# Routing the first three batches of a mixture of experts inside the attention before it, with the attention's loop written out

**Trace summary.** The page is one execution under the profiler, slowest core; times in us unless marked ns, Lnnn a source line. Parts: engine busy times, 40 slices in busy tenths (PEclk is TensorE's granted clock), DMA queues, the critical chain, the costliest instruction groups (busy, mean ns, idle before and its releaser), DMA issues. The chain is left out here.

```text
span 1879.9 us, 31318 instructions
## 1 busy us (share of the span) xinstructions
PE 1473.5 (78%) x10605; PEld 1041.0 (55%) x10605; DVE 1054.8 (56%) x3062; ACT 835.7 (44%) x1841; POOL 368.2 (20%) x555
## 2 busy tenths in 40 slices
PE   2878896898899899779999999868865337864298
PEld 0445453565566666566666666658862216742177
DVE  3656663887777766435455555453127874256733
ACT  1456663565665665345656555514541113321110
POOL 1222221533323323000000000034042310011030
PEclk8799997899999999899999999959986658875589
DMA  4242211100000000050000000015643000020110
GB/s 123 60 141 75 72 39 79 41 21 1 21 21 21 21 12 11 1 164 1 1 0 0 0 0 0 0 49 170 179 142 135 0 1 1 0 67 0 34 35 23
DMA packets 61949, 82.90 MB, mean 44 GB/s; under 512 B 8278, under 2 KB 49408, under 8 KB 59904
## 3 DMA queue, kind: packets, MB, share of 16 engines
q1 hardware_dynamic: 59008, 75.50, 13.9%
q0 software_dynamic: 2816, 5.77, 1.0%
HBM read 55.83 MB, written 17.96 MB: 39 GB/s over the span
## 5 line engine op out<-in xcount | busy, mean ns | idle before, releaser
L1556 DVE TENSOR_REDUCE L0a_neg_max<-L0a_psA 128x1 f32<-128x512 f32 (+3 forms) x256 | 109.1, 484 | 77.0 <-PE L0a_psA L1384 75.7
L1355 ACT ACTIVATE arena<-L0a_psB 128x512 f32<-128x512 f32 (+1 forms) x192 | 90.8, 525 | 56.6 <-PE L0a_psB L1409 56.4
L2332 PE MATMUL L0f_psR<-arena,L0f_hT 128*128 128x512 f32 x192 | 104.4, 645 | 13.9 <-ACT L0f_hT L2206 11.1
L2146 POOL TENSOR_TENSOR L0f_qk<-L0f_qk,L0f_part 128x512 f32<-128x512 f32 x64 | 81.1, 1267 | 148.4 <-DVE L0f_part L2414 148.4
L1737 ACT ACTIVATE L1a_probs<-L1a_psS,L1a_neg_max 128x512 f32<-128x512 f32 (+3 forms) x128 | 67.1, 527 | 67.1 <-DVE L1a_neg_max L1938 67.1
L1381 PE MATMUL L0a_psA<-L0a_k_stack,L0a_q_stack 96*128 96x512 bf16 (+3 forms) x256 | 68.4, 319 | 33.0 <-DMA L0a_k_stack<-L0a_k_rows 22.7
L1898 DVE SCALAR_TENSOR_TENSOR L1a_look<-L1a_th_look,const_f 128x512 f32<-128x512 f32 x34 | 23.5, 692 | 124.0 <-ACT L1a_th_look L1728 124.0
L2403 DVE TENSOR_REDUCE L0f_norms<-L0f_squares 128x8 f32<-128x512 f32 x64 | 43.7, 683 | 73.8 <-ACT L0f_squares L2211 73.7
L1825 PE MATMUL L1a_psS<-L1a_xT,L1a_proj 128*128 128x512 f32 (+3 forms) x256 | 85.0, 454 | 0.0
L1722 ACT ACTIVATE L1a_proj<-L1a_psJ 128x512 f32<-128x512 f32 x136 | 82.0, 603 | 3.4 <-PE L1a_psJ L1796 2.1
L1405 PE MATMUL L0a_psB<-L0a_q_stack,L0a_k_stack 99*128 99x512 bf16 (+3 forms) x256 | 66.7, 313 | 17.8 <-ACT L0a_q_stack L1347 17.8
(11 more groups left out here) (522 smaller groups left out, 3972.3 us busy)
## 6 DMA issues: line engine op xcount, KB each, us to landing
arena<-in_L1f_up SPq DMA_DIRECT2D x53, 258.0 KB
arena<-in_L3f_gate_up SPq DMA_DIRECT2D x4, 1536.0 KB, 11.2
L0a_q_rows<-L0a_parts SPq DMA_DIRECT2D x36, 128.0 KB, 2.5
L0a_q_stack<-L0a_q_rows SPq DMA_DIRECT2D x48, 96.0 KB
L0a_k_stack<-L0a_k_rows SPq DMA_DIRECT2D x48, 96.0 KB
L0f_v_over<-L0f_v SPq DMA_DIRECT2D x8, 520.0 KB, 5.8
L1f_x_slot<-L1f_slots SPq DMA_DIRECT2D x53, 64.0 KB
L1f_slots_out<-L1f_y_slot SPq DMA_DIRECT2D x53, 64.0 KB
```

The source lines that it names most:

```text
L1355: act.activation(probs[:, n % PSLOTS, unit_at[u]:unit_at[u] + unit_width_t(u)], psB[:, u, 0:unit_width_t(u)], ACT.Exp).then_inc(probs_read ...
L1556: last = dve.tensor_reduce(neg_max[:, n % 2, i:i + 1], psA[:, m % 2, at:at + (i + 1) * P], AX, ALU.max, negate=True)
L2146: pool.tensor_tensor(at, at, part[:, n % 2, :], ALU.add).then_inc(added_swapped, 1)
L2332: last = pe.matmul(ps, hT[:, t * P:(t + 1) * P], w["wqkv"][:, l, "qkv".index(kind), :], start=True, stop=True)
```

**Timings so far.**

| what | before |
|---|---|
| median of three runs, us | 1887.04 |
| the profiled execution, us | 1882.0 |
| span of its trace, us | 1879.9 |
| PE busy, us (share) | 1473.5 (78%) |
| DVE busy, us (share) | 1054.8 (56%) |
| ACT busy, us (share) | 835.7 (44%) |
| POOL busy, us (share) | 368.2 (20%) |
| bytes moved by DMA, MB | 82.90 |

**Reference program.**

```python
x = x + _L1_attn_ref(_layernorm(x, axis=-1), L1_attn_w_qkv, L1_attn_w_out)
x = x + _L1_ffn_ref(_layernorm(x, axis=-1), L1_ffn_router_w, L1_ffn_router_b, L1_ffn_W1, L1_ffn_b1, L1_ffn_W2, L1_ffn_b2)
...
def _L1_ffn_ref(x, router_w, router_b, W1, b1, W2, b2):
    logits = jnp.einsum('bsd,de->bse', x, router_w) + router_b
    topk_scores, topk_idx = jax.lax.top_k(logits, TOP_K)
    topk_gates = jax.nn.softmax(topk_scores, axis=-1)
...
    def expert_step(acc, params):
        w1, bb1, w2, bb2, c = params
        h = jax.nn.relu(jnp.einsum('bsd,df->bsf', x, w1) + bb1)
        y = jnp.einsum('bsf,fd->bsd', h, w2) + bb2
        return (acc + y * c[..., None], None)
```

**Change tried.** The loops over batches in the attention become written-out code on all engines, and the work for the two heads past the end is left out. In batches 1, 2 and 3 of the attention the batch before is normalised and routed (statistics behind head 0, the normalised rows and their transposes behind head 1, logits behind head 2, the choice behind heads 6 and 7, or both in head 3 in the last batch). In the last batch the counts, rows and tables of batches 0 to 2 follow behind heads 3, 4 and 5, GpSimd scatters their 12 blocks (24 issues), and SyncE loads the first seven tiles, all inside the attention. The groups are now (0, 1, 2) and (3), 31 + 15 = 46 tiles, and the ring has seven places. Batch 3 is routed during the first tiles. The router's bias is added by VectorE when the logits are taken, not by a matmul. A class `Routing` holds the data and a class `Router` the steps; `choose`, `count`, `find_rows` and `find_experts` keep their arithmetic, but rows are found from a copy of the counts in SBUF.

```diff
...
-    RING, YR, GR = 4, 3, 2 * TB
...
+    YR, GR = 3, 2 * TB
+
+    NORM_AT, LOGITS_AT, COUNT_AT, ROWS_AT = 0, 1, 3, 3
+    WEIGH_AT = (6, 8)
+    BIAS_AT = 10
+    COMBINE_AFTER = 5
...
+                stored_to = 0
+                for n in range(RING, N):
+                    if TILES[n][1] == 0:
+                        sp.wait_ge(r.tables_ready, TILES[n][0])
+                    sp.wait_ge(h_ready, (n - RING + 1) * FC)
+                    m.load_weights_of(sp, n)
+                    m.load_tokens_of(sp, n)
+                    if n > RING:
+                        store(stored_to)
+                        stored_to += 1
+                for n in range(stored_to, N):
+                    store(n)
...
+                r.ln.root(pool, 0)
+                pool.wait_ge(r.ln.ready, TB)
+                pool.wait_ge(r.rows_ready, 1)
+                m.scatter(pool, NG - 1)
...
                 copy_slot(0)
                 for n in range(N):
                     if n + 1 < N:
                         copy_slot(n + 1)
                     rectify(n)
-                    for g in range(1, NG):
-                        if n == (1, LATE_GATES - 1)[g - 1]:
+                    if n == NORM_AT:
+                        r.copy_turned(act, 0)
+                    for g in range(NG):
+                        if n == WEIGH_AT[g] - 1:
                             exp_of_margin(g)
...
-                route(0)
-                count(0)
-                for b in range(1, B):
-                    route(b)
-                count(1)
                 turn_slot(0)
                 at = {}
                 for n in range(N + 1):
                     if n < N:
-                        g, i = TILES[n]
-                        if i == 0:
-                            pe.wait_ge(tables_ready, g + 1)
-                        at[n] = pe.value_load(down_from[0:1, n:n + 1], min_val=0, max_val=(E - 1) * FC * P)
+                        if TILES[n] == (NG - 1, 0):
+                            pe.wait_ge(r.tables_ready, 1)
+                        at[n] = pe.value_load(m.down_from[0:1, n:n + 1], min_val=0, max_val=(E - 1) * FC * P)
                     if n + 1 < N:
                         turn_slot(n + 1)
                     if n < N:
                         expand(n)
-                    if n == LATE_PLACES:
-                        count(NG - 1)
+                    if n == NORM_AT:
+                        r.turn(pe, 0, LAST_B)
+                    if n == LOGITS_AT:
+                        r.find_logits(pe, 0)
+                    if n == COUNT_AT:
+                        pe.wait_ge(r.logits_taken, 1)
+                        r.count(pe, NG - 1, 1)
                     if n >= 1:
                         contract(n - 1, at[n - 1])
...
-                statistics(0)
-                statistics(1)
-                normalise(0)
-                for b in range(2, B):
-                    statistics(b)
-                choose(0)
-                find_rows(0)
-                find_experts(0)
-                for b in range(1, B):
-                    normalise(b)
-                weigh(0)
-                choose(1)
-                find_rows(1)
-                find_experts(1)
+                r.ln.vector(dve, 0, r.x(LAST_B), lambda t: m.xn[:, LAST_B * TB + t, :])
                 for n in range(max(combining) + 1):
-                    if n == 2:
-                        weigh(1)
-                    if n == LATE_CHOICE:
-                        choose(NG - 1)
-                    if n == LATE_PLACES:
-                        find_rows(NG - 1)
-                        find_experts(NG - 1)
-                    if n == LATE_GATES:
-                        weigh(NG - 1)
+                    if n == LOGITS_AT:
+                        r.take_logits(dve, 0, LAST_B)
+                        for k in range(2):
+                            r.choose(dve, c, 0, LAST_B, k)
+                    if n == ROWS_AT:
+                        r.take_counts(dve, NG - 1)
+                        r.find_rows(dve, c, NG - 1)
+                        r.find_experts(dve, c, NG - 1)
+                    for g in range(NG):
+                        if n == WEIGH_AT[g]:
+                            weigh(g)
...
-MOE_GROUPS = ((0,), (1, 2), (3,))
+MOE_GROUPS = ((0, 1, 2), (3,))
...
+class Routing:
+
+
+    E, FC, RING = 8, 4, 7
+    UP = FC * P + FC
...
+    def load_weights_of(self, sp, n):
+
+        at = sp.value_load(self.up_from[0:1, n:n + 1], min_val=0, max_val=(self.E - 1) * self.UP)
+        sp.dma_start(self.up[:, n % self.RING, :],
+                     self.core.dram["L1f_up"][:, bass.ds(at, self.UP)]).then_inc(self.loaded[n % self.RING], 16)
+
+    def load_tokens_of(self, sp, n):
+
+        g, i = self.tiles[n]
+        if i == 0:
+            sp.wait_ge(self.scattered[g], 2 * 16 * len(self.tokens[g]))
+        sp.dma_start(self.x_slot[:, n % self.RING, :],
+                     self.slots[g][i * P:(i + 1) * P, :]).then_inc(self.loaded[n % self.RING], 16)
+
+    def scatter(self, pool, g):
+
+        for t in self.tokens[g]:
+            for k in range(2):
+                pool.indirect_dma_start(
+                    out=self.slots[g][:, :],
+                    out_offset=bass.IndirectOffsetOnAxis(ap=self.row_idx[:, k, t:t + 1], axis=0),
+                    in_=self.xn[:, t, :], in_offset=None).then_inc(self.scattered[g], 16)
...
+    def turn(self, pe, n, b):
+        for t in range(TB):
+            pe.wait_ge(self.ln.ready, n * TB + t + 1)
+            last = pe.transpose(self.psT[:, t * P:(t + 1) * P], self.m.xn[:, b * TB + t, :], self.core.ident)
+        last.then_inc(self.turned, 1)
+
+    def copy_turned(self, act, n):
+        act.wait_ge(self.turned, n + 1)
+        if n >= 1:
+            act.wait_ge(self.logits_done, n)
+        act.activation(self.m.xT[:, :], self.psT[:, :], ACT.Copy).then_inc(self.xt_ready, 1)
+
+    def find_logits(self, pe, n):
+        E = self.m.E
+        pe.wait_ge(self.xt_ready, n + 1)
+        for t in range(TB):
+            last = pe.matmul(self.psL[:, t * E:(t + 1) * E], self.m.xT[:, t * P:(t + 1) * P],
+                             self.m.w["router"][:, :], start=True, stop=True)
+        last.then_inc(self.logits_done, 1)
+
+    def take_logits(self, dve, n, b):
+        m, E = self.m, self.m.E
+        dve.wait_ge(self.logits_done, n + 1)
+        dve.tensor_tensor(m.logits[:, b * TB:(b + 1) * TB, :], self.psL[:, 0:TB * E].rearrange("p (t e) -> p t e", e=E),
+                          m.w["router_b"].unsqueeze(1).to_broadcast([P, TB, E]), ALU.add).then_inc(self.logits_taken, 1)
...
+    def take_counts(self, dve, g):
+        m, nt = self.m, len(self.m.tokens[g]) + 1
+        dve.wait_ge(self.counted, 1)
+        dve.tensor_copy(m.counts[:, 0:nt, :],
+                        self.psL[:, 0:nt * m.E].rearrange("p (t e) -> p t e", e=m.E)).then_inc(self.counts_taken, 1)
...
     LN_AT, TURN_AT = 3, 5
+
+    ROUTED = (None, (0, 1, 1, 2, 6, 7), (0, 1, 1, 2, 6, 7), (0, 1, 1, 2, 3, 3))
+    COUNT_AT = 3
...
+                m.zero_slots(sp)
                 load_parts(core, sp, "L2f", ("qkv", "out"))
+                sp.wait_ge(r.tables_ready, 1)
+                for n in range(m.RING):
+                    m.load_weights_of(sp, n)
+                for n in range(m.RING):
+                    m.load_tokens_of(sp, n)
 
             @block.gpsimd
             def _(pool):
                 ln.root(pool, 0)
-                with pool.Fori(0, B) as b:
-                    ln.root(pool, b + 1)
+                for b in range(B):
+                    if b >= 1:
+                        r.ln.root(pool, b - 1)
+                    if b + 1 < B:
+                        ln.root(pool, b + 1)
+                pool.wait_ge(r.ln.ready, (B - 1) * TB)
+                pool.wait_ge(r.rows_ready, 1)
+                pool.wait_ge(m.zeroed, 16 * m.zero_fills)
+                m.scatter(pool, 0)
...
-                with act.Fori(0, B) as b:
+                for b in range(B):
                     for h in range(H):
-                        sum_tanhs(b, h + 1)
+                        n = b * H + h
+                        if n + 1 < HEADS:
+                            sum_tanhs(b, h + 1)
...
+                    if b >= 1 and u == 0:
+                        if h == routing(b, 2) + 1:
+                            pe.wait_ge(r.xt_ready, b)
+                        if h == routing(b, 3) + 1:
+                            pe.wait_ge(r.logits_taken, b)
+                        if b == B - 1 and h == COUNT_AT + 1:
+                            pe.wait_ge(r.counts_taken, 1)
...
-                with pe.Fori(0, B) as b:
+                for b in range(B):
                     for h in range(H):
-                        look_sums(b, h + 1)
+                        n = b * H + h
+                        if n + 1 < HEADS:
+                            look_sums(b, h + 1)
                         scores(b, h)
-                        if h + 2 == H:
```

(153 more changed lines are left out.)

363 lines of the change are left out of this document (149 added, 214 removed).

**Forecast.** The prediction took TensorE to bound attention and tiles, with waits for token loads in the tiles, and nothing to bound the routing between, where TensorE waits. Its terms, -38 - 23 + 8 = -53 us, gave 1834 us, range 1817 to 1856.

**Effect.** Faster: a run takes 3.3% less time than it did.

The changed kernel takes 1826.58 us, the median of 4 runs (1819.61 to 1829.44), against 1886.78 us for the kernel before (4 runs). The ratio is 0.9672, 95% interval 0.9642 to 0.9702: 60.2 us less.

The account below looks back on a forecast made before the run.

Parts of the forecast that it names:

- The gap of 43 us: Between attention and first tile: 43 us of routing removed, 5 us left for handover and normalising batch 3, 38 us saved.
- The tiles' 130 us: Tile stage: 53 tiles in 130 us become 46 in 97, plus 5 for batch 3 and 5 for clock: 107, 23 saved.
- the busy share: In the tiles: with seven places the loads should hide, and a tile falls from 2.37 to 2.1 us (2.37 x 72.45 / 82).
- The return of the clock: At the start of the tiles: if the clock drops at the handover, its return costs some 5 us more.
- The 24 scatters of the changed kernel: On GpSimd, at 0.986 us each: start about three heads before the attention's end and just fit there.
- Leaving out the work for the two heads past the end: In the attention: half a head's projection is 2.2 us; dropping both heads saves about 10 us of TensorE, partly filler in waits.
- The routing inside the attention: Three batches' routing in the attention: about 7 us of matmuls at full clock and perhaps 9 us of stalls from VectorE.
- the prediction wrote 8: Whole attention: routing comes in, the two extra heads and loop ends go out; net 8 us lost.
- Written-out code might have come late from memory: Strongest way to slower: in the attention, each of 32 heads takes 2 us longer, making 1898 us; chance of slower overall 0.04.
- The forecast sum of 53 us: Whole kernel: 38 us saved before the tiles, 23 in them, 8 lost in the attention; the tail unchanged.

**Why the prediction was right, and where it was not.**

The prediction said 1834 us, between 1817 and 1856, and faster; 1826.6 us was measured.

**The main cause.** The routing stood between the attention and the first tile: the normalising and the logits of all four batches, the choice of experts of three. TensorE had nothing else to do there; it was busy 21.73 of 43 us with the routing's own small matmuls at a granted clock of 0.54. Moved under the attention's heads, the routing of three batches cost about 3 us there, and the time from the attention's last transposes to the first tile fell from 44.0 to 5.1 us. The rest of the gain, 24.6 us in the tiles, pays only together with this move. With the larger first group and the longer ring alone, routing left where it was, the kernel took 1888.4 us against 1885.4 (ratio 1.0022): the tiles were 30.6 us shorter, but 24 scatters in a row ahead of them, at 1.28 us from start to start, made the gap 23.7 us longer, and the tail grew by 9.6. With the move, seven places and still 53 tiles it took 1847.4 us, and 46 tiles in place of 53 gave 20.8 us more. With the ring cut back to four places the changed kernel took 1834.5 us, 7.9 us more than with seven, of which a part can be the clock's.

**The gap of 43 us was to become 5: right, with one reading wrong.** It became 5.1 us, 4.87 of them a wait for the clearing of semaphores between the layers. The prediction said that TensorE waited there for VectorE's routing and for GpSimd's scatters. It did not wait for the scatters. These are TensorE's waits of the kernel before in its gap (total, times, longest), and the last of the 8 scatters ahead of its first tile:

```profile
PE L1f_psT L880 <- DVE L1f_xn L91: 12.5, 2, 8.1
PE L1f_psL L898 <- DVE L1f_both L1010: 6.4, 2, 3.4
PE L1f_psL L889 <- ACT L1f_xT L837: 2.8, 4, 0.8
```

```profile
1248.23 0.96 POOL L816 DMA_INDIRECT L1f_slots<-L1f_xn,L1f_row_idx  x1 [0.30 <-issue]
```

The first tile began at 1262.3 us, 13 us after that scatter. Ahead of it TensorE waited for the normalised rows and then for VectorE's choice for batches 1 and 2, as their counts stood in its program before the tile. Scatters held the first tile only where 24 of them came ahead of it.

**The tiles' 130 us were to become 107: right.** They took 104.8. In the steady part a tile cost 2.1 us, as forecast from the busy share: seven empty tiles added 14.8 us, once 3.5 us of clock are taken off. The waits for token loads, 8.2 us of 90 before, went. TensorE's groups by line of the changed kernel over its tiles (busy, mean ns, idle before):

```profile
L822 PE MATMUL L1f_psY<-arena,L1f_hT 128*128 x344 | 46.9, 280 | 3.9 <-DVE L1f_y_slot L892 3.0 <-ACT L1f_hT L778 0.7 <-issue 0.2
L806 PE MATMUL L1f_psX<-const_f,L1r_x_slot 128*128 128x128 f32 x46 | 13.7, 299 | 6.1 <-PEq L140 4.9 <-issue 0.9
```

Its transposes (L806) now wait 4.9 us for the handover and no longer for a load; with the ring cut to four places 9.8 us of such waits came back. The return of the clock was priced at 5 us and cost 3.8 in the profiled execution: the granted clock averaged 0.80 over the first 19 us, which is 7.6 us at half clock. In other executions with the same code up to there it cost some 7 (14.5 us at half clock), so this term is good to some 3 us only.

**The 24 scatters of the changed kernel were said to just fit under the attention's last three heads: they fit, mis-sized.** They were priced at 0.986 us, the time that one is busy, 24 us in all; from start to start they are 1.30 us apart ((1223.04 - 1193.17) / 23), so they took 30.8. They had 37 us until the attention's last transposes (1230.3) and 42 to the first tile (1235.4). By this arithmetic, counts that came one head later, some 12 us, would have made the first tile wait; that was not tried.

**Leaving out the work for the two heads past the end was to save 10 us of TensorE: wrong.** This is the step that failed outright. The prediction called this work partly filler in waits, and still took it for a saving; it was filler altogether. It looked like work on a full engine, 349.58 of 360 us busy, but in the last two heads TensorE waits for the softmax on VectorE and ScalarE, and this work stood in those waits. With the loop written out and the two heads left out, and nothing else changed, the attention grew by 3.1 us and the kernel took 1886.4 us, as before (ratio 1.0008). TensorE's timeline of the changed kernel shows what remained:

```profile
1207.91 0.66 PE L1903 MATMUL L1a_psP<-const_f,L1a_probs 128*128 128x128 f32 x4 [1.64 <-DVE L1a_probs L2029]
1209.74 0.63 PE L1903 MATMUL L1a_psP<-const_f,L1a_probs 128*128 128x128 f32 x4 [1.18 <-ACT L1a_probsT L1797]
1211.21 0.41 PE L1903 MATMUL L1a_psP<-const_f,L1a_probs 128*128 128x128 f32 x2 [0.84 <-ACT L1a_probsT L1797]
1212.09 4.00 PE L1910 MATMUL L1a_psO<-L1a_probsT,L1a_proj 128*128 128x512 f32 x8 [0.47 <-ACT L1a_probsT L1797]
...
1220.06 0.65 PE L1903 MATMUL L1a_psP<-const_f,L1a_probs 128*128 128x128 f32 x4 [1.42 <-DVE L1a_probs L2029]
1221.89 0.89 PE L1903 MATMUL L1a_psP<-const_f,L1a_probs 128*128 128x128 f32 x4 [1.18 <-ACT L1a_probsT L1797]
1223.62 0.66 PE L1903 MATMUL L1a_psP<-const_f,L1a_probs 128*128 128x128 f32 x2 [0.84 <-ACT L1a_probsT L1797]
1224.75 4.48 PE L1910 MATMUL L1a_psO<-L1a_probsT,L1a_proj 128*128 128x512 f32 x8 [0.47 <-ACT L1a_probsT L1797]
1229.92 0.66 PE L1968 MATMUL L1a_psO<-const_f,L1a_yT 128*128 128x128 f32 x4 [0.69 <-ACT L1a_yT L1840]
1235.45 0.45 PE L806 MATMUL L1f_psX<-const_f,L1r_x_slot 128*128 128x128 f32 x1 [4.87 <-PEq L140]
```

Waits of 1.18, 0.84 and 0.47 us stand between the transposes, the clock falls, and the weighing of values takes 4.00 us and then 4.48. With the two heads put back it takes 2.32 us and the attention is 2.5 us shorter, at no change in the whole (1825.5 us): the tiles of that execution were 2.1 us longer, at a clock of 0.54 over their first 14 us, and the clock there varies between executions by more than that.

**The routing inside the attention was priced at 7 us of matmuls and 9 us of stalls: too much.** It cost 385.9 - 382.8 = 3.1 us over the written-out attention without it. Its matmuls are 5.4 us of busy time, of which these two groups are the most:

```profile
L1071 PE MATMUL L1a_psP<-w_L1f_router,L1r_xT 128*128 128x8 f32 x24 | 2.9, 246 | 0.0
L1058 PE MATMUL L1a_psP<-const_f,L1r_xn 128*128 128x128 f32 x12 | 1.8, 273 | 0.0
```

The stalls did not come: between 950 and 1200 us TensorE's waits are 7.2 us, as they were before between 945 and 1190. The attention lost 6.2 us in all where the prediction wrote 8 (its own terms, 7 + 9 - 10, add to 6). One term was 13 us too high, and the 10 us set against it as a saving were a loss of 3. That the attention's sum came out near is luck: two errors of 13 us cancelled.

**Written-out code might have come late from memory, 2 us in each of 32 heads: this way to slower did not appear.** With the loop written out, without the two heads and without the routing, the kernel is neither faster nor slower, and in the changed kernel the attention's body is as full as in the loop (349.87 against 349.58 of 360 us).

The forecast sum of 53 us is below the 60.2 of the medians. By the traces the change gave 58.0 us where it acts; the 2 us left are within the spread of single executions (1819.6 to 1829.4 us).

**What to carry to other kernels.**

A stage that starts with a serial chain of small steps and issues on one engine is best begun under the stage before, once it is known that its inputs are ready there; price it by the time from start to start, not by the busy time of one. A change that makes such a chain longer (here a larger first group, with 24 scatters ahead of the first tile in place of 8) can gain nothing while the chain stands between the stages and much once it is hidden, so measure them together. And the busy share of an engine in the body of a software pipeline did not hold for its last rounds: work that looks wasted there may fill waits that remain when it is gone, so read the waits of those rounds first.

**What the runs showed of the hardware.**

Ten microseconds of matmuls that nobody reads made the attention 2.5 us shorter. Without them TensorE had waits of 0.5 to 1.6 us in its last two heads. The granted clock, which is at 2.4 or at 1.2 GHz, then averaged 0.81 over 27 us, and eight matmuls took 4.00 to 4.63 us in place of 2.32, the longest twice as long. The Trainium skill, "TensorE: Matmul & The Clock Gate", Part 1, calls the throttled state the default, which activity releases. These traces agree: the clock was 1.00 in the last two heads where the matmuls filled the waits, and 0.81 where the waits stayed. The handover between the layers lowered it in both: after full heads, 4 idle microseconds were followed by 14 us at a mean clock of 0.54. How much is lost there differs between executions of the same code: 7.6 us at half clock in one, 14.5 in another.

The 24 scatters took 1.30 us each, from start to start, beside a busy attention, and 1.28 us where TensorE was busy 5.41 of 30 us beside them (1258.90 to 1288.24 us): the attention beside them adds next to nothing. "GPSIMD Engine Reference", Key points, in the Trainium skill names GpSimd as the only engine for indirect transfers; in these traces all of them stand on its queue, so their number times this spacing is the price.
